# Second expert layer of a macaron block: finished rows go from the expert tiles straight to the output

**Profile.** The page is one execution under the profiler, slowest core; times in us unless marked ns, Lnnn a source line. Parts: engine busy times, 40 slices in busy tenths (PEclk is TensorE's granted clock), DMA queues, the critical chain, the costliest instruction groups (busy, mean ns, idle before and its releaser), DMA issues.

```text
span 539.9 us, 14778 instructions
## 1 busy us (share of the span) xinstructions
PE 472.1 (87%) x5104; PEld 358.7 (66%) x5104; DVE 352.6 (65%) x1064; ACT 279.9 (52%) x642; POOL 194.7 (36%) x220
## 2 busy tenths in 40 slices
PE   3889999999979999999999999997988989999810
PEld 3778999898734555555555555553556979999800
DVE  5855555756757788888888888879524575555511
ACT  0132555565445566666665666664474555566400
POOL 5471743342044343112212221101770026047863
PEclk9777999999975899999999999999698989999965
DMA  8972333257414344343233333320111113234152
GB/s 278 386 263 69 117 95 100 66 146 225 140 44 146 99 136 123 120 121 101 86 122 94 93 123 119 118 69 5 52 52 55 50 55 114 70 94 123 47 155 68
DMA packets 73607, 61.24 MB, mean 113 GB/s; under 512 B 8008, under 2 KB 65736, under 8 KB 73280
## 3 DMA queue, kind: packets, MB, share of 16 engines
q1 hardware_dynamic: 69440, 51.90, 31.1%
q0 software_dynamic: 4096, 8.40, 5.3%
HBM read 31.43 MB, written 28.84 MB: 112 GB/s over the span
## 4 chain that ended last, share of the span: by engine, by line
PE 62%; DVE 16%; DMA 6%; issue 5%; ACT 4%; POOL 3%; SPq 2%; DVEq 1%; POOLq 0%
PE pM L766 13%; PE pE L753 13%; PE pO L898 7%; DVE nmax L1303 6%; PE pM L857 4%; PE pE L882 3%; PE pA L820 3%; POOL xh_all L433 3%; PE pE L795 3%; PE pM L832 3%; ACT region L598 2%; PE pE L832 2%; PE pB L745 2%; PE pC L911 2%; PE pC L934 2%
## 5 line engine op out<-in xcount | busy, mean ns | idle before, releaser
L543 ACT ACTIVATE region<-pE,region 128x128 f32<-128x128 f32 x368 | 105.0, 369 | 90.8 <-PE pE L753 88.6
L1303 DVE TENSOR_REDUCE nmax<-pM 128x2 f32<-128x512 f32 (+1 forms) x174 | 111.4, 682 | 37.1 <-PE pM L857 36.3
L598 ACT ACTIVATE region<-pE 128x1024 f32<-128x1024 f32 x93 | 95.3, 1025 | 57.1 <-PE pE L882 55.4
L753 PE MATMUL pE<-region 128*128 128x128 f32 x736 | 99.7, 279 | 2.3 <-DVE region L1193 2.3
L766 PE MATMUL pM<-w_sb,region 128*128 x736 | 100.2, 281 | 1.3 <-ACT region L543 0.9
L753 PEld LDWEIGHTS pE<-region 128*128 128x128 f32 x736 | 91.6, 195 | 3.0 <-DVE region L1193 2.5
L766 PEld LDWEIGHTS pM<-w_sb,region 128*128 128x128 f32 x736 | 91.8, 196 | 2.2 <-issue 2.0
L433 POOL DMA_INDIRECT xh_all<-slot_y,slot_i x64 | 62.0, 969 | 66.8 <-DMA slot_y<-region 49.2
L421 POOL DMA_INDIRECT slot_x<-xh_all,slot_i x64 | 62.7, 980 | 52.8 <-DVE slot_i L1171 34.6
L1193 DVE COPY region<-w_sb 128x644 f32 x92 | 50.5, 548 | 39.1 <-issue 36.0
L898 PE MATMUL pO<-region,vaug 128*32 128x256 f32 (+1 forms) x1024 | 57.9, 346 | 0.0
(11 more groups left out here) (137 smaller groups left out, 609.5 us busy)
## 6 DMA issues: line engine op xcount, KB each, us to landing
qs<-stack_q SPq DMA_DIRECT2D x32, 192.0 KB
ks<-stack_k SPq DMA_DIRECT2D x32, 192.0 KB
region<-slot_x SPq DMA_DIRECT2D x92, 64.0 KB, 1.9
slot_y<-region SPq DMA_DIRECT2D x92, 64.0 KB, 1.8
slot_x<-region SPq DMA_DIRECT2D x2, 1728.0 KB, 8.9
stack_q<-parts SPq DMA_DIRECT2D x16, 192.0 KB, 2.1
stack_k<-parts SPq DMA_DIRECT2D x16, 192.0 KB, 2.2
w_sb<-in_w1b SPq DMA_DIRECT2D x1, 2576.0 KB
```

Source lines behind the costliest of these rows:

```text
L543: i = nc.scalar.activation(hT[c % 2][:, k, :], pE[:, (c % 2) * 512 + k * P:(c % 2) * 512 + (k + 1) * P], ACT.Gelu, bias=w1_st[c % 4][:, F ...
L598: nc.scalar.activation(dst, score_banks(B, u).rearrange("p (a b t) -> p a b t", a=2, t=w), ACT.Exp).then_inc(s["e_sb"], 1)
L753: i = pe.matmul(pE[:, (c % 2) * 512 + k * P:(c % 2) * 512 + (k + 1) * P], w1_st[c % 4][:, k * P:(k + 1) * P], xsT[c % 2], start=True, stop ...
L1303: V.tensor_reduce(nmax[r][:, blk, hh, g0:g0 + n], banks[u % 2].rearrange("p (n w) -> p n w", w=w), AX.X, ALU.max, negate=True).then_inc(s[ ...
```

**Old kernel.**

- time, median of 3: 536.39 us (536.14 to 539.04)
- profiled execution: time, span: 541.7 us, 539.9 us
- busy: TensorE, VectorE, ScalarE, GpSimd: 472.1, 352.6, 279.9, 194.7 us
- granted TensorE clock, mean of the profiled execution: 0.919
- share of the chain that ended last: TensorE, VectorE, DMA, ScalarE, GpSimd: 62%, 16%, 6%, 4%, 3%
- indirect DMAs of GpSimd, gathers: 64, 969 ns each
- indirect DMAs of GpSimd, scatters: 64, 980 ns each

**Task.**

```python
def _L0_ffn_ref(hidden_states, Wr, W1, b1, W2, b2):
    x = hidden_states.reshape(b * s, d)
    router_probs = jax.nn.softmax(x @ Wr, axis=-1)
    expert_idx = jnp.argmax(router_probs, axis=-1)
    p_max = jnp.max(router_probs, axis=-1, keepdims=True)
    def expert_mlp(w1, bb1, w2, bb2):
        h = jax.nn.gelu(x @ w1 + bb1, approximate=False)
        return h @ w2 + bb2
    outs = jax.vmap(expert_mlp)(W1, b1, W2, b2)
    onehot = jax.nn.one_hot(expert_idx, e, dtype=x.dtype)
    next_states = jnp.einsum('te,etd->td', onehot, outs)
    return (p_max * next_states).reshape(b, s, d)

x = x + 0.5 * _L0_ffn_ref(_layernorm(x), Wr, W1, b1, W2, b2)
x = x + _L0_attn_ref(_layernorm(x), Wq, Wk, Wv, Wo)
x = x + 0.5 * _L0_ffn_ref(_layernorm(x), Wr, W1, b1, W2, b2)
```

**Change tried.** In the second layer a slot row is 258 numbers wide: the normalized row, x, half the probability and the token's number, scattered together by one indirect DMA. Each tile loads the normalized part and the rest in two DMAs; VectorE multiplies the biased result by the probability and adds x in the slot order, and GpSimd scatters the tile to the output by the token numbers. Unused slots are filled beforehand by 46 DMAs, four an attention step, with rows whose number lies out of bounds, so that the scatter leaves them out. The gathers, the two large GpSimd operations, the last additions and the stores of slot tiles and of the output go. The routing of both groups of the second layer is cut in parts that stand between other VectorE work, and the first group's rank matmuls move from the end of step 13 into its middle, to another PSUM bank.

```diff
+ROW = 2 * D + 2
+REST = D + 2
+NEAR = 5
...
+        rows = sb("rows", [P, NT, ROW])
+        xh_all = rows[:, :, 0:D]
+        x_sb = rows[:, :, D:2 * D]
+        pmax = rows[:, :, 2 * D:2 * D + 1].rearrange("p t o -> p (t o)")
+        token_i = rows[:, :, 2 * D + 1:ROW].rearrange("p t o -> p (t o)").bitcast(I32)
+        pad_row = sb("pad_row", [P, ROW])
...
+        yx = [carve(REST) for t in range(NEAR)] + [region[1][:, t * REST:(t + 1) * REST] for t in range(NS - NEAR)]
...
+                        sp.dma_start(xs[t % XR], slot_r[g][r0:r0 + P, 0:D]).then_inc(e["load"][t % XR], 16)
+                        if t == NEAR:
+                            sp.wait_ge(s["pv_ps"], 2 * NB)
+                        sp.dma_start(yx[t], slot_r[g][r0:r0 + P, D:ROW]).then_inc(e["load"][t % XR], 16)
...
-                    store(t)
                     if f == 0:
+                        store(t)
...
+                for n in range(4 * B[1], min(4 * B[1] + 4, NS)):
+                    clear_rows(n)
+
+            def clear_rows(n):
+
+                g = 0 if n < NSG[1][0] else 1
+                r0 = (n - NSG[1][0] * g) * P
+                sp.dma_start(slot_r[g][r0:r0 + P, :], pad_row[:]).then_inc(slots_clear2[g], 16)
...
-            sp.wait_ge(s["fin_x0"], 2)
-            store_out(0, T0[1][1] // 2)
-            store_out(T0[1][1] // 2, T0[1][1] // 2)
-            for k in range(GT[1][1] // 4):
-                sp.wait_ge(s["fin_x"], k + 1)
-                store_out(T0[1][1] + 4 * k, 4)
-            sp.wait_ge(fin_o, 16 * (2 + GT[1][1] // 4))
+            sp.wait_ge(fin_o, 16 * NS)
...
+                        out=(slot_x, slot_r)[f][g], out_offset=bass.IndirectOffsetOnAxis(ap=slot_i[:, t:t + 1], axis=0),
+                        in_=xh_all[:, t, :] if f == 0 else rows[:, t, :], in_offset=None).then_inc(fs[f]["scattered"][g], 16)
...
+                if is_step(B, 14):
+                    scatter(1, 0, 10, 14)
                 if has(B, -2):
                     r_power(nxt(B, -2))
                 if is_step(B, 13):
-                    scatter(1, 0, 0, GT[1][0] // 2)
+                    scatter(1, 0, 0, 10)
                 if is_step(B, 14):
-                    scatter(1, 0, GT[1][0] // 2, GT[1][0])
+                    scatter(1, 0, 14, GT[1][0])
 
             steps(pool, pool_step)
-            for b in (NB - 2, NB - 1):
-                r_power((0, b))
+            def put(t0, t1):
+
+                for t in range(t0, t1):
+                    pool.wait_ge(fs[1]["y"], t + 1)
+                    nc.gpsimd.indirect_dma_start(
+                        out=out, out_offset=bass.IndirectOffsetOnAxis(ap=yx[t][:, D + 1:REST].bitcast(I32), axis=0),
+                        in_=yx[t][:, 0:D], in_offset=None, bounds_check=NT * P - 1, oob_is_err=False).then_inc(fin_o, 16)
+
+            r_power((0, NB - 2))
+            put(0, 3)
+            r_power((0, NB - 1))
+            put(3, 9)
             scatter(1, 1, GT[1][0], NT)
-            stored(1, 0)
-            n = GT[1][0]
-            for t in range(n):
-                gather(1, t, fin_y[4])
-            pool.wait_ge(fin_y[4], 16 * n)
-            nc.gpsimd.tensor_tensor(xh_all[:, 0:n, :], xh_all[:, 0:n, :],
-                                    pmax[:, 0:n].rearrange("p (t o) -> p t o", o=1).to_broadcast([P, n, D]), ALU.mult).then_inc(s["fin_x0"], 1)
-            pool.wait_ge(s["fin_x0"], 1)
-            nc.gpsimd.tensor_tensor(x_sb[:, 0:n, :], xh_all[:, 0:n, :], x_sb[:, 0:n, :], ALU.add).then_inc(s["fin_x0"], 1)
-            stored(1, 1)
-            for t in range(n, NT):
-                gather(1, t, fin_y[(t - n) // 4])
-
+            put(9, NS)
...
+                if is_step(B, 13):
+                    pe.wait_ge(s["r_lg"], B[1] - 3)
+                    ranks(2, pA)
...
-                if is_step(B, 13):
-                    pe.wait_ge(s["m_neg"], 12 * (NB - 1) + 6)
-                    ranks(2, pM[0])
...
+                    V.tensor_tensor(ys[c % 4], pM[c % 2][:, 0:D], w1_st[c % 4][:, F + FC:W1W], ALU.add).then_inc(e["yb" if f else "y"], 1)
+                    if f == 1:
+                        dve.wait_ge(e["yb"], t + 1)
+                        V.scalar_tensor_tensor(yx[t][:, 0:D], ys[c % 4], yx[t][:, D:D + 1], yx[t][:, 0:D],
+                                               ALU.mult, ALU.add).then_inc(e["y"], 1)
...
+            dve.wait_ge(s["pad_zero"], 1)
+            V.tensor_copy(pad_row[:, 2 * D + 1:ROW].bitcast(I32), cf_sb[:, C_PAD:C_END]).then_inc(s["pad_id"], 1)
+            V.tensor_copy(token_i, token_f).then_inc(s["token_id"], 1)
...
+                if is_step(B, 13):
+                    choose(2)
...
+                if is_step(B, 13):
+                    places(2, pA, 0)
...
+                    places(2, pA, 1)
...
+                if is_step(B, 13):
+                    places(2, pA, 2)
...
+                if is_step(B, 13):
+                    half_probability(2)
+                    places(2, pA, 3)
...
-                if is_step(B, 13):
-                    places(2, pM[0])
...
             tile(0, 8)
-            places(3, pA)
+            places(3, pA, 0)
             tile(0, 9)
-            experts_of(3)
+            places(3, pA, 1)
             tile(0, 10)
             half_probability(3)
+            places(3, pA, 2)
             tile(0, 11)
-            tiles_between(12, 40)
+            places(3, pA, 3)
+            tile(0, 12)
+            experts_of(3)
+            tile(0, 13)
+            tiles_between(14, 40)
...
-            for k in range(GT[1][1] // 4):
-                dve.wait_ge(fin_y[k], 64)
-                for t in range(T0[1][1] + 4 * k, T0[1][1] + 4 * k + 4):
-                    i = V.scalar_tensor_tensor(x_sb[:, t, :], xh_all[:, t, :], pmax[:, t:t + 1], x_sb[:, t, :], ALU.mult, ALU.add)
-                i.then_inc(s["fin_x"], 1)
```

More of the change, by code:

```diff
@@ L52 @@
 C_HALF = C_ONES + NE
-C_END = C_HALF + NT
+C_TOKEN = C_HALF + NT
+C_PAD = C_TOKEN + NT
+C_END = C_PAD + 1
+ROW = 2 * D + 2
+REST = D + 2
+NEAR = 5
 ALU = mybir.AluOpType
@@ L76, in dram @@
             return nc.dram_tensor(name, shape, dt, kind="Internal").ap()
-        slot_x = [dram(f"slot_x{g}", [NSM[g] * P, D]) for g in range(2)]
-        slot_y = [dram(f"slot_y{g}", [NSM[g] * P, D]) for g in range(2)]
+        slot_x = [dram(f"slot_x{g}", [NSG[0][g] * P, D]) for g in range(2)]
+        slot_y = [dram(f"slot_y{g}", [NSG[0][g] * P, D]) for g in range(2)]
+        slot_r = [dram(f"slot_r{g}", [NSG[1][g] * P, ROW]) for g in range(2)]
         stack_q = [dram(f"stack_q{r}", [6, P, 256], BF16) for r in range(2)]
@@ L83, in build @@
         max_d = [dram(f"max_d{r}", [48, 256], BF16) for r in range(2)]
-        x_sb = sb("x_sb", [P, NT, D])
+        rows = sb("rows", [P, NT, ROW])
[4 more added lines that the diff above has]
+        pad_row = sb("pad_row", [P, ROW])
         w1_sb = sb("w1_sb", [P, NE, W1W])
@@ L100, in build @@
         ones8 = cf_sb[:, C_ONES:C_ONES + NE]
-        minus_half = cf_sb[:, C_HALF:C_END]
+        minus_half = cf_sb[:, C_HALF:C_TOKEN]
+        token_f = cf_sb[:, C_TOKEN:C_PAD]
         ident_b = cb_sb[:, 0:128]
@@ L106, in build @@
         mask_k = cb_sb[:, 448:512]
-        xh_all = sb("xh_all", [P, NT, D])
         st_all = sb("st_all", [P, NT, 6])
@@ L133, in build @@
         slot_i = sb("slot_i", [P, NT], I32)
-        pmax = sb("pmax", [P, NT])
         st3 = [sb(f"st3{r}", [P, 2, 6]) for r in range(2)]
@@ L201, in build @@
             r_stats r_aggr r_veps r_pow r_xh r_copied r_tps r_tsb r_lps r_lg
-            lnst lnpow xh tr trc lg chain diff lexp route rank ranks_sb place ts fin_x fin_x0""".split()
+            lnst lnpow xh tr trc lg chain diff lexp route rank ranks_sb place ts pad_zero pad_id token_id""".split()
         s = {n: sem(n) for n in names}
@@ L214, in build @@
         for f in range(2):
-            e = {n: sem(f"{n}{f}") for n in "w1c xT xTc up gelu down y".split()}
+            e = {n: sem(f"{n}{f}") for n in "w1c xT xTc up gelu down yb y".split()}
             e["scattered"] = [sem(f"scattered{f}_{g}") for g in range(2)]
@@ L219, in build @@
             fs.append(e)
-        fin_y = [sem(f"fin_y{k}") for k in range(5)]
+        slots_clear2 = [sem(f"slots_clear2{g}") for g in range(2)]
         fin_o = sem("fin_o")
@@ L314, in clear @@
             def clear(g):
-                sp.dma_start(slot_x[g].rearrange("(p t) d -> p t d", t=NSM[g]), zeros[:, 0:NSM[g], :]).then_inc(slots_clear[g], 16)
+                sp.dma_start(slot_x[g].rearrange("(p t) d -> p t d", t=NSG[0][g]), zeros[:, 0:NSG[0][g], :]).then_inc(slots_clear[g], 16)
             clear(0)
@@ L342, in load @@
                         sp.wait_ge(e["scattered"][1], 16 * GT[f][1])
-                    sp.dma_start(xs[t % XR], slot_x[g][(t - NSG[f][0] * g) * P:(t - NSG[f][0] * g + 1) * P, :]).then_inc(e["load"][t % XR], 16)
+                    r0 = (t - NSG[f][0] * g) * P
+                    if f == 0:
```

(55 more changed lines are left out.)

**Predicted.** The prediction took the kernel's end as serial behind the last expert tile; -18.7 (end) - 3 (weight copy) - 4 (routing) + 0.5 (start) + 1 (scatters) = -24.2 us, giving 512 us, range 505 to 521.

**Effect.** Change in run time: -2.7%.

The changed kernel took 523.08 us (median of 4, 518.14 to 525.65) against 536.34 us: ratio 0.9731, 95% interval 0.9675 to 0.9788. The profiled execution took 525.65 us, with a span of 523.8 us.

What follows compares the result with a forecast made beforehand.

Steps and rivals of the forecast that it cites:

- the serial end: After the last bias addition: of 25.4 us, some 6.7 us remain with gathers, last additions and stores gone, so 18.7 us go.
- the same ending of about 3.5 us: At the program's end: behind the last scatter the ending of about 3.5 us stays, within the 6.7 us remaining.
- 4 us for the routing of the first group in parts: Attention behind the first routing's slot computation: low clock loses some 5.4 us, of which cutting the chain regains 4.
- The 3 us for the delayed weight copy: Second layer at 504 to 515: without GpSimd's two large operations, one 4.57 us weight copy is undelayed; tiles end 3 us sooner.
- the term for the end: The serial work behind the last bias addition shrinks from 25.4 to some 6.7 us: 18.7 us gained.
- The multiply-add per tile: Second layer's tiles on VectorE: added work against 0.39 us of waiting for TensorE, so just off the path.
- 46 scatters: GpSimd in the second layer: output scatters end near 509, hardly before the last tile at 511; 1 us allowed.
- The clearing transfers: 46 added transfers that run under attention; no separate cost in the sum.
- the 0.5 us for the start: Kernel start: two small added operations cost 0.5 us.
- The feared way to a slower time: GpSimd's output scatters: bounds checks cost 2.1 us instead of 1.26, 37 run on to 540, time about 541 us; slower 0.03.

**Why the prediction was right in direction and wrong in size.**

The forecast was 512 us; the kernel took 523.1 us, and 520.7 us in a second set, from 536.3 and 535.7 us. So 13 to 15 us were gained, where 24 were forecast.

**The main cause of the gain was seen rightly: the serial end.** From the last bias addition of the second layer to the end of the program the kernel before takes 25.4 us in one trace and 27.3 us in another (store, twelve gathers in a row, additions, stores), the changed kernel 11.7 us in each of two. Two executions near the median times, of 533.1 and 518.1 us span (taken on different chips), differ by 15.0 us, of which the end gives 15.6; everything ahead of it comes out 0.6 us longer in sum.

**The step that failed most: the size of what remains at the end.** The prediction said that a multiply-add, one scatter and "the same ending of about 3.5 us" remain, 6.7 us in all. It was 11.7. The 3.5 us stood for what follows the last output store in the kernel before, read as a fixed ending. They were the visible rest of the instruction that ends GpSimd's program, called DRAIN in the trace: before the change it ended 7.9 us behind the last gather, while the additions and stores ran beside it. After the change the last indirect DMA is the last work of the kernel, and the drain lies bare: all rows have landed by 515.9, the drain ends at 523.6. With the scatters of the last five tiles left out, and all of the arithmetic kept, the kernel took 512.5 us against 520.7 beside it, and its end came 3.1 us behind the last bias addition instead of 11.7. This term is 5.0 us of the shortfall: what follows the landing took 7.9 us instead of 3.5, and the last scatter started 0.8 us behind the multiply-add, which the 6.7 us did not hold.

**The second step that failed: 4 us for the routing of the first group in parts.** The forecast took them from the low clock behind the chain of slot computations. Net the change gave little or nothing: between step 13 of attention's 16 and the first tile of the second layer the two traces before show 59.0 and 56.5 us, the two after 61.0 and 56.8. The low clock did not go with the chain: the 10 us from 375 to 385 ran at a granted clock of 0.67 of full speed after the change and at 0.63 before. In all four traces a stretch at the lower of the two levels (1.2 of 2.4 GHz) follows the routing, of about 10.5 and 14 us before and 7 and 10.5 us after, so it became somewhat shorter, but the time as a whole did not. With this routing put back in one chain the changed kernel took 522.4 us, 1.7 us more, within the spread of its times.

Two things had been left out of the sum. First, the rows now carry the probability, which must be ready ahead of their scatters; in the trace with one chain that costs 1.48 us of waiting for ScalarE and 0.88 us of work, and what it costs in parts no run shows. Second, the order on GpSimd: fourteen scatters, one every 1.27 us, stand ahead of two small operations that VectorE needs (inverse deviations for a normalization). VectorE waits 5.97 us in one trace and 4.32 us in another. In the first of them TensorE then stands for 1.92 us and the clock falls: the 7 us from 392 to 399 ran at a granted clock of 0.52, which is almost all the lower level, and sixteen attention matmuls took 1.51 us instead of 0.86. In the second no low clock follows this wait. With the two operations ahead of the four scatters the kernel took 518.6 us, the wait was 0.94 us and that stretch kept its full clock. The intervals of 520.7 and 518.6 overlap, so how much the order costs on average stays open; routing in parts with the order mended and routing in one chain differ by 3.8 us, clear of the spread. That is against a chain made longer by the probability; even with the order mended the stretch from step 13 to the second layer took 56.7 us, no less than in the quicker of the two traces of the kernel before (59.0 and 56.5).

**The 3 us for the delayed weight copy were true of one execution only.** In the first trace before, one copy started 0.25 us after GpSimd's large operation and took 4.57 us instead of 0.50. In the second trace the last copy had started 0.40 us ahead of that operation and nothing was delayed; instead the gathers began later and the end was 1.9 us longer. This term and a part of the term for the end were one cost, GpSimd busy for 10 us at the wrong time, and the first trace showed one form of it. Together the two terms were forecast at 21.7 us; between the two executions near the medians they gave 15.0 us, 5.0 less by the drain and 1.7 less since the copy's delay was absent there.

**What held.** The multiply-add per tile is off the path but for some tenths of a microsecond: tiles follow each other every 1.90 us as before, and tiles 12 to 45 take 62.7 us against 62.1 without a delayed copy. GpSimd keeps up with 46 scatters: the last starts 0.8 us behind the last multiply-add. The clearing transfers cost nothing that shows: from the first exponential of step 4 to that of step 13, which holds 30 of the 46, it is 140.1 us before and 139.9 after. Step 13 starts no later than before (353.6 and 352.1 against 355.2 and 352.6), so the 0.5 us for the start do not show either. The routing of the second group, also in parts, moved nothing: 34.6 us from tile 0 to tile 12 before, 34.8 after. The feared way to a slower time did not occur either: scatters that check bounds start every 1.28 us where they follow back to back, where 2.1 us had been feared (1019 ns each on average; a gather took 969).

**What to carry to other kernels.**

Ask what the last instruction of each engine at the program's end is waiting for, and date it from that engine's own last work: an ending that looks fixed may be the tail of something that started earlier, and it comes into the open when the work beside it goes. When work is moved on an in-order engine, look at what small, awaited operation now stands behind it. And take a term from two traces of the kernel before if it hangs on two instructions that meet within half a microsecond.

**What the runs showed of the hardware.**

GpSimd's drain ends 7.9 us behind the end of the last indirect gather and 8.7 to 9.1 us behind the last indirect scatter, in the seven traces of this case, although in the changed kernel the data had landed long before (515.9 against 523.6). What it does in that time the runs do not show, nor whether it takes as long behind other work of GpSimd than an indirect DMA. That the scatter's own record does not tell of the landing agrees with the Trainium skill, Perfetto Trace Analysis, section DMA Instruction — SWDGE (GPSIMD), by which the record ends when the descriptors are written: the last record ends at 514.55, SyncE passes its wait for the landings by 515.9.

A large two-input operation of GpSimd held up a VectorE copy from SBUF to SBUF for its whole length, in the one case where the copy started behind it. The timeline of the kernel before, first trace, VectorE beside the operation that began at 504.49 and took 4.46 us:

```profile
504.74 4.56 DVE L1193 COPY region<-w_sb 128x644 f32 x1 [0.44 <-issue]
509.22 0.28 DVE L1206 TENSOR_TENSOR region<-pM,region 128x128 f32<-128x128 f32 x1
```

The copy ends 0.35 us behind it. The additions from PSUM in the second trace (500.55, 0.29 us) ran beside the same operation at their usual length. The Trainium skill, SBUF — State Buffer, section SBUF: two separate sides, calls the port pair that VectorE and GpSimd share "an exclusive lock, not a bandwidth split"; both traces agree.
